# Turning the second attention's output: eight products of 128 stationary columns in place of sixteen of 64

**Profiler page.** One profiled execution on the slowest core, in us unless ns is written; L12 is line 12 of the kernel. 1 busy time (PEld: TensorE's weight loads), 2 busy tenths in 40 slices (PEclk: granted clock), 3 DMA queues, 4 the chain that ended last, 5 costly groups with the idle time before them and its releaser, 6 DMA issues.

```text
span 241.9 us, 3592 instructions; the slowest of 8 cores (237.1 to 241.9 us)
## 1 busy us (share of the span) xinstructions
PE 218.0 (90%) x1173; PEld 137.6 (57%) x1182; DVE 156.4 (65%) x483; ACT 108.1 (45%) x205; POOL 53.9 (22%) x66
## 2 busy tenths in 40 slices
PE   7997899989797898999869999998989998989894
PEld 2534566466533535888748888553545365265453
DVE  1457656668670673877988475756787855318983
ACT  2566567585564303524233334024368642741330
POOL 7100472022143226692650010120000000001000
PEclk9999679999979999999999999999999997997999
DMA  5879224000000066000000000000000000000001
GB/s 118 171 169 299 59 46 194 3 0 0 1 3 0 14 126 170 0 4 0 0 0 0 3 0 3 0 0 1 0 4 0 0 3 0 0 0 3 0 0 45
DMA packets 7072, 8.70 MB, mean 36 GB/s; under 512 B 2399, under 2 KB 5407, under 8 KB 7054
## 3 DMA queue, kind: packets, MB, share of 16 engines
q1 hardware_dynamic: 6334, 7.68, 12.3%
q10 hardware_dynamic: 720, 0.79, 1.3%
HBM read 8.20 MB, written 0.26 MB: 35 GB/s over the span
## 4 chain that ended last, share of the span: by engine, by line
PE 62%; DVE 17%; ACT 12%; issue 4%; DMA 2%; POOL 2%; DVEq 0%; another core or an unknown queue 0%; ACTq 0%; POOLq 0%
PE banks L751 10%; PE banks L488 7%; PE banks L505 7%; PE banks L768 7%; PE banks L222 6%; PE banks L470 6%; PE banks L452 4%; PE banks L521 3%; ACT a_pt L583 3%; ACT c_pt L583 2%; PE banks L474 2%; ACT head_keys L570 2%; DMA X<-in_x 2%; PE banks L513 1%; PE banks L1012 1%
## 5 line engine op out<-in xcount | busy, mean ns | idle before, releaser
L222 PE MATMUL banks<-zeros_bf 128*128 128x512 bf16 x163 | 41.6, 399 | 2.1 <-POOL zeros_bf L1372 1.4
L638 DVE CUSTOM_DVE_ANT_0 sums<-banks,mask 128x256 bf16<-128x256 f32 (+2 forms) x64 | 28.4, 488 | 12.4 <-PE banks L470 11.7
L470 PE MATMUL banks<-head_keys,qs 128*128 128x512 f32 (+2 forms) x96 | 35.7, 410 | 0.7 <-issue 0.6
L488 PE MATMUL banks<-qs,head_keys 128*128 128x512 f32 (+2 forms) x96 | 32.1, 392 | 3.6 <-ACT a_pt L583 2.1
L222 PEld LDWEIGHTS banks<-zeros_bf 128*128 128x128 bf16 x169 | 16.4, 102 | 21.4 <-issue 5.8
L583 ACT ACTIVATE a_pt<-banks 128x384 f32<-128x384 f32 (+1 forms) x48 | 23.6, 530 | 8.4 <-PE banks L488 8.0
L488 PEld LDWEIGHTS banks<-qs,head_keys 128*128 128x128 f32 x96 | 16.6, 197 | 18.0 <-ACT a_pt L583 8.5
L768 PE MATMUL banks<-w,moe_hid 128*128 128x128 f32 (+1 forms) x192 | 22.9, 276 | 2.9 <-DVE X L890 2.9
L768 PEld LDWEIGHTS banks<-w,moe_hid 128*128 128x128 f32 (+1 forms) x192 | 22.4, 191 | 4.4 <-issue 3.7
L641 DVE TENSOR_REDUCE c_negmax<-banks 128x1 f32<-128x512 f32 x32 | 20.9, 686 | 5.9 <-PE banks L470 5.8
L470 PEld LDWEIGHTS banks<-head_keys,qs 128*128 128x128 f32 x96 | 17.3, 193 | 10.0 <-issue 7.6
(11 more groups left out here) (215 smaller groups left out, 319.3 us busy)
## 6 DMA issues: line engine op xcount, KB each, us to landing
w_raw<-in_W1T SPq DMA_DIRECT2D x2, 704.0 KB, 8.3
w_raw<-in_W2T SPq DMA_DIRECT2D x2, 704.0 KB, 10.5
w<-in_W3T SPq DMA_DIRECT2D x2, 512.0 KB, 14.7
wv_wide<-in_Wv SPq DMA_DIRECT2D x1, 512.0 KB, 6.4
bv_wide<-in_bv SPq DMA_DIRECT2D x1, 512.0 KB, 7.6
a_pt<-in_wmod ACTq DMA_DIRECT2D x1, 384.0 KB, 9.4
w<-in_W3T SPq DMA_DIRECT2D x1, 384.0 KB, 13.2
X<-in_x SPq DMA_DIRECT2D x1, 256.0 KB, 4.2
```

Of the source, the lines that this page charges most:

```text
L222: self.nc.tensor.matmul(bank[:, 0:n], self.zeros[:, 0:P], self.zeros[:, 0:n], start=True, stop=True)
L470: last = nc.tensor.matmul(bank[:, c:c + att.keys(q)], qs[:, s, q * P:(q + 1) * P], self.head_keys(h)[:, 0:att.keys(q)], start=True, stop=True)
L488: last = nc.tensor.matmul(bank[:, c:c + S - first], self.head_keys(h)[:, kb * P:(kb + 1) * P], qs[:, s, first:S], start=True, stop=True)
L638: last = nc.vector.tensor_tensor_reduce(sums, bank[:, c:c + keys], sh["mask"][:, S - keys:S], 1.0, LOWEST, ALU.add, ALU.max, top)
```

**Timings so far.**

- median of 3 runs: 243.76 us (243.68 to 244.99)
- profiled execution: time / span of its slowest core: 243.58 / 241.9 us
- TensorE busy: 218.0 us (90%)
- VectorE busy / ScalarE busy: 156.4 us (65%) / 108.1 us (45%)
- chain that ended last: TensorE / VectorE / ScalarE: 62% / 17% / 12%
- turning products (L521): records, busy: 64, 7.2 us
- granted clock, 197.0 to 200.7 us / 200.7 to 203.2 us: 0.92 / 0.50
- granted clock, 214.0 to 217.7 us / 217.7 to 220.4 us: 0.93 / 0.50

**Reference program.**

```python
att = jnp.einsum('bhst,bhtd->bhsd', p, v)
out = att.reshape(S, B, D, H).sum(axis=-1).reshape(B, S, D)
...
x = x + ga * _L1_attn_ref(h, ...)
```

**Modification.** For the second attention alone, the heads of a group are laid into the bank in another order (0, 2, 1, 3), so that the even heads of the pairs stand in partitions 0 to 63 and the odd ones in 64 to 127. Two copies bring them to `pairs`, 64 partitions with two rows of queries each, even heads beside odd ones; in the last group VectorE makes the second copy. Each of eight products then has 128 stationary columns (two halves of 64 queries) over 64 partitions. The table of gates shrinks by half.

```diff
+    def place_of_sums(self, h):
+        return h if self.causal else 2 * (h % 2) + h // 2
...
-                for a in range(2):
-                    out = bank[64 * a:64 * (a + 1), 0:16 * (dk + 1)].rearrange("p (t r c) -> p r t c", t=2, r=8)
-                    for r in range(8):
-                        last = nc.tensor.matmul(out[:, r], ot[:, r:S:8], w["heads"][:, r, a, :, :],
-                                                start=True, stop=True)
+                pairs = sh["pairs"][0:2 * SPARE, :, :]
+                out = bank[:, 0:16 * (dk + 1)].rearrange("p (t r c) -> p r t c", t=2, r=8)
+                for r in range(8):
+                    last = nc.tensor.matmul(out[:, r], pairs[:, :, r:S:8], w["heads"][0:2 * SPARE, r, :, :],
+                                            start=True, stop=True)
...
-            for half in att.halves(g):
-                part = slice(att.blocks(*half)[0] * P, (att.blocks(*half)[-1] + 1) * P)
-                nc.scalar.activation(sh["ot"][:, part], sh["pv"][:, part], ACT.Copy).then_inc(sem["ot_ready"], 1)
+            if att.causal:
+                for half in att.halves(g):
+                    part = slice(att.blocks(*half)[0] * P, (att.blocks(*half)[-1] + 1) * P)
+                    nc.scalar.activation(sh["ot"][:, part], sh["pv"][:, part], ACT.Copy).then_inc(sem["ot_ready"], 1)
+            else:
+
+                for a in range(1 if g == att.groups - 1 else 2):
+                    nc.scalar.activation(sh["pairs"][0:2 * SPARE, a, :], sh["pv"][2 * SPARE * a:2 * SPARE * (a + 1), :],
+                                         ACT.Copy).then_inc(sem["ot_ready"], 1)
...
+        if kind == "PV" and not att.causal and k == (att.groups - 1, TB - 1):
+            g = k[0]
+            dve.wait_ge(sem["pv_ready"], g + 1)
+            self.slot("OT", g - 1).wait_ready(dve)
+            nc.vector.tensor_copy(sh["pairs"][0:2 * SPARE, 1, :], sh["pv"][2 * SPARE:4 * SPARE, :])\
+                .then_inc(sem["ot_ready"], 1)
...
+        C.shared["pairs"] = sb("c_pairs", [P, 2, S])
```

More of the change, by code:

```diff
@@ L53, in __init__ @@
         self.scale = 1.0 / math.sqrt(self.dk)
+        self.copies = 1 if causal else 2
         self.keep = {"HT": (22 if causal else 38) * BANK, "M": 4 * BANK, "KB": (5 if causal else 2) * BANK, "K": 2 * BANK, "Q": BANK,
@@ L430, in tensor @@
             if kind == "OT":
-                pe.wait_ge(sem["ot_ready"], sum(k) + 1)
+                pe.wait_ge(sem["ot_ready"], att.copies * (sum(k) + 1))
             if kind == "P1":
@@ L495, in tensor @@
                 wait_all(pe, w["vaug_ready"])
-                wait(pe, sem["ot_ready"], g)
+                wait(pe, sem["ot_ready"], g * att.copies)
             u, c = att.place[kb]
@@ L504, in tensor @@
             for h in range(4):
-                last = nc.tensor.matmul(pv[SPARE * h:SPARE * (h + 1), first:S], self.vaug[:, kb, 4 * g + h, :],
+                rows = SPARE * att.place_of_sums(h)
+                last = nc.tensor.matmul(pv[rows:rows + SPARE, first:S], self.vaug[:, kb, 4 * g + h, :],
                                         pt[:, g % 2, h, c:c + S - first], start=kb == 0, stop=kb == TB - 1)
@@ L602, in vector @@
         nc, att, sh, w, sem = self.nc, self.att, self.shared, self.w, self.sem
+        k = tuple(k)
         qs = sh["qs"]
@@ L1237, in adaln_two_layers @@
         c["gamma"], c["beta"] = sb("c_gamma", [P, 1]), sb("c_beta", [P, 1])
-        c["heads"] = sb("c_heads", [P, 8, 2, 2, L1.dk + 1])
-        sign = c["heads"][:, :, :, :, :].rearrange("p r a t c -> p (r a t c)")[:, 0:4 * D]\
-            .rearrange("p (n d) -> p n d", n=4)
+        turned_gates = sb("c_heads", [P, 16 * 2 * (L1.dk + 1)])
+        c["heads"] = turned_gates[:, 0:16 * (L1.dk + 1)].rearrange("p (r t c) -> p r t c", r=8, t=2)
+        sign = turned_gates[:, 0:4 * D].rearrange("p (n d) -> p n d", n=4)
         a["hot"] = sb("a_hot", [P, L0.per])
@@ L1403, in _ @@
             nc.gpsimd.tensor_copy(c["places"][:, :, :, :], c_places_raw[:, :, :, :]).then_inc(ready["c_places"], 1)
-            ones = sh["ident"][:, :].rearrange("p (t a c) -> p a t c", t=2, a=2)
+            ones = sh["ident"][:, 0:2 * SPARE].rearrange("p (t c) -> p t c", t=2)
             gate = mods[:, 2, 2, :].rearrange("p (r d) -> p r d", d=L1.dk)
             for t in range(2):
[L1408 to L1413, removed]
+                nc.gpsimd.tensor_tensor(c["heads"][:, :, t, 0:L1.dk],
+                                        ones[:, t, 0:L1.dk].unsqueeze(1).broadcast_to([P, 8, L1.dk]), gate, ALU.mult)\
+                    .then_inc(ready["c_heads"], 1)
+                nc.gpsimd.tensor_copy(c["heads"][:, :, t, L1.dk], ones[:, t, L1.dk:L1.dk + 1].broadcast_to([P, 8]))\
                     .then_inc(ready["c_heads"], 1)
```

**Forecast.** TensorE was taken to set the pace through the turning products in both groups. No saving there plus 0.5 us for the first group's second copy gave 243.76 + 0.5 = 244.2 us, range 241.0 to 245.2.

**Effect.** The kernel now needs 1.1% more time.

The change takes 246.33 us (median of 5 runs, 245.59 to 246.92) where the kernel before took 243.76 us (5 runs, 242.52 to 244.99); the ratio is 1.0111, with a 95% interval of 1.0072 to 1.0150. It is slower.

A forecast was written before the change was run, and what follows sets the result against it.

The forecast's parts named there:

- the stride is paid per column: Turning products' weight loads: 216 ns for 64 strided columns, against a line near 135 ns, taken as a per-column stride price.
- the products therefore save nothing: Both groups' turning products: records halve from 32 to 16, but each loads twice the columns, so no saving.
- The size: Turning products after the change: about 0.22 us a record and 3.5 us a group.
- strongest way to a slower end: Turning products: strided 128-column loads cost over twice 64-column ones, say 0.5 us a group, giving 245.3 us; slower 0.12.
- The second copy: First group, ScalarE: two copies run one behind the other, so the products start about 0.5 us later.
- The last group's second copy: Last group: VectorE, free from 212.87, copies beside ScalarE, which starts at 213.41; nothing moves there.
- the sum's silence on the clock: Whole-kernel sum: 243.76 + 0.5 = 244.2 us, with no term for low clock behind the products.
- something that could go: Low clock behind the products may vanish if 0.111 us is fixed per record: 239.5 to 240.7 us; faster 0.23.

**Why the prediction was wrong.**

The prediction said 244.2 us, within 241.0 to 245.2; the kernel took 246.33 us, 1.1% more than the 243.76 us before.

The main cause: behind the two groups of turning products TensorE was granted 1.2 GHz for 17.1 us in every core, where it had been 3.4 or 6.8 us, and what follows the products ran longer for it. Of a mean loss of 3.05 us a core, 2.5 us are the stretches behind the products and 0.9 us the products themselves, with 0.4 us gained ahead of them. The products lost because they read their 128 stationary columns at stride eight, and that is paid per column: halving their number saved nothing, and they took 4.02 us a group in place of 3.5 to 3.6 us. The order of the columns decides most of both terms. When the copies wrote the columns consecutively and all else stayed as in the change, the same eight products took 1.98 us a group, the low clock was 6.8 us, and the kernel took 0.987 of the time before (0.982 to 0.993). The stretch between the groups was still 14.0 to 14.1 us there; from the second group to the end, where the clock no longer fell, it was 23.0 to 23.1 us in place of 24.7.

Point by point:

- That the stride is paid per column, and that the products therefore save nothing, was right. The prediction read it from three rows: loads of 107 ns for 32 consecutive columns, 191 ns for 128, 216 ns for 64 strided ones. It put 64 consecutive columns near 135 ns; with them the runs showed 135 ns. With the new copies and over 64 partitions, a record of a product with 64 and with 128 columns took 0.058 and 0.124 us in consecutive order, 0.113 and 0.251 us at stride eight: about twice for the stride and about twice for the columns.
- The size was short: it expected 0.22 us a record and 3.5 us a group, and 0.251 us and 4.02 us were measured. The 0.5 us a group stood in the prediction as its strongest way to a slower end, at 245.3 us.
- The second copy was put at 0.5 us, on the reading that TensorE already waited for the first. It did not: the copy ended at 196.63 us and score products ran until 197.09. So the second copy cost 0.2 us, 2.32 against 2.12 us from the start of the last value products to the turning. The last group's second copy, on VectorE, cost nothing, as said.
- The step that failed is the sum's silence on the clock. It took the stretches behind the products as they stood, and named the low clock only as something that could go. It grew instead, from 12.8 to 14.9 us between the groups and from 24.3 to 24.7 us behind the second, as means of the cores. This is the largest term, and it stood in no forecast, not even in the slower one, whose 0.5 us a group came true.

That the low clock makes the stretch longer is shown by what it does to one product, 512 columns of zeros in bf16: 0.22 us at a granted clock of 1.00 and 0.46 us at 0.50, in the profile after. It also shows within a single kernel: where sixteen strided products over all partitions ran with the new copies, a core with 3.4 us of low clock took 13.4 us between the groups and a core with 10.2 us took 15.0 us, with the same 3.61 us of products. Over all cores of the seven kernels compared, the stretch was 12.4 us with no low clock behind the first group and 14.6 to 15.1 us with 10.2 us of it, whatever the copies and products. The new copies and the new places of the heads do not make the loss by themselves: sixteen products over all partitions with them took as long as the kernel before (ratio 1.0018, 0.9982 to 1.0053), and sixteen in consecutive order had 12.4 us between the groups in six of eight cores. Whether they bear on the clock is open, since in the former kernel three cores had 10.2 us of low clock behind the first group, where before none had over 3.4.

What in the products the clock answers to is not settled. Over half of the partitions, sixteen strided products had the 17.1 us in six of eight cores, and over all partitions in none; but the change with its eight products over all partitions still had them in six of eight and ran at 1.0167 of the time before (1.0115 to 1.0219). In consecutive order over half of the partitions, eight products had 6.8 us and sixteen had 3.4 or none. The stride, the halved partitions and the long loads all seem to bear on it, each in the traced execution of one or two kernels; how they act is not shown. Putting products of zeros between the loads did not hold the clock, so this could not be tried by itself.

**What to carry to other kernels.**

The time of a product with few moving columns goes with its weight load (here records of 0.058 to 0.251 us for loads of 135 to 331 ns), so count the columns that are loaded and their stride, not the products; the cheap remedy here was to let the copy that is made anyway write them in order. And where such a block stands between denser work, read the granted clock behind it before and after: here the first group's products grew by 0.5 us and the stretch behind them by 2.1 us, and with sixteen strided products over half of the partitions the stretch grew as much in six of eight cores though the products hardly did (3.61 against 3.5 us).

**What the runs showed of the hardware.**

- Products whose 32-bit stationary columns are read at a stride of eight numbers cost about twice those in order: 0.251 against 0.124 us a record for 128 columns, 0.113 against 0.058 us for 64, with loads of 331 against 188 ns and 212 against 135 ns. The Trainium skill, "SBUF — State Buffer", section "Door 1: The DMA port swizzle", says that consecutive accesses within 16 bytes run at full bandwidth and that each one to a new such line pays; these runs agree in direction, and no run here tried a smaller stride.
- ScalarE's copy of 64 x 512 numbers took 588 ns when it read PSUM at stride eight and 587 ns in order: there the reordering was free.
- The strided products took 4.02 us a group at a mean granted clock of 0.91 and of 0.67 alike; a bf16 product of 512 columns behind them took 0.46 us at 0.50, where it takes 0.22 us at 1.00.
- The granted clock fell to 1.2 GHz while TensorE's records left no gap (4.00 of 4.00 us in the second group, at a mean clock of 0.67). The Trainium skill, "TensorE: Matmul & The Clock Gate", section "HAM oscillation — how this bites in real kernels", tells of idle gaps as what brings the low clock back; between the records here there was none. Whether the engine idles within a record, which moves 34 columns in 0.251 us, no view shows.
